# Grid weights and decay read from PSUM, and the mixer's wide VectorE operations in four pieces of 256 columns

**Trace summary.** One profiled execution on the slowest core, in us unless ns is written; L12 is line 12 of the kernel. 1 busy time (PEld: TensorE's weight loads), 2 busy tenths in 40 slices (PEclk: granted clock), 3 DMA queues, 4 the chain that ended last, 5 costly groups with the idle time before them and its releaser, 6 DMA issues.

```text
span 3729.2 us, 33872 instructions
## 1 busy us (share of the span) xinstructions
PE 2549.7 (68%) x10680; PEld 1648.7 (44%) x10680; DVE 2323.3 (62%) x3092; ACT 1343.0 (36%) x2326; POOL 2145.8 (58%) x2052
## 2 busy tenths in 40 slices
PE   2556767676586757758676675757667675776788
PEld 2434445444454445434444443434445443444443
DVE  3655767575576757657675666757657675666661
ACT  1323333343333324323342333324333342433364
POOL 5564666566476656656566475646657566566600
PEclk6778888888798888879887897878878888888899
DMA  4232323323233232322323232222322323232300
GB/s 142 75 96 72 96 84 89 88 87 100 74 88 92 87 91 86 98 80 79 93 84 98 72 103 77 85 86 86 94 85 82 92 85 98 81 86 82 84 10 11
DMA packets 139226, 314.68 MB, mean 84 GB/s; under 512 B 68912, under 2 KB 69296, under 8 KB 134960
## 3 DMA queue, kind: packets, MB, share of 16 engines
q0 software_dynamic: 98304, 268.57, 25.0%
q1 hardware_dynamic: 40880, 45.58, 3.7%
HBM read 305.62 MB, written 8.40 MB: 84 GB/s over the span
## 4 chain that ended last, share of the span: by engine, by line
DVE 35%; another core or an unknown queue 31%; PE 16%; issue 12%; ACT 5%; DVEq 0%; DMA 0%; ACTq 0%; SPq 0%
DVE weighed L1044 8%; PE work_ps L472 5%; DVE scores L1079 4%; PE points_ps L513 3%; DVE products L1072 3%; DVE scores L1059 3%; DVE products L1056 2%; PE work_ps L494 2%; PE work_ps L573 2%; PE kv_ps L525 1%; PE work_ps L603 1%; DVE state_p L1117 1%; DVE state_q L1114 1%; DVE state_o L1104 1%
## 5 line engine op out<-in xcount | busy, mean ns | idle before, releaser
L457 POOL DMA_INDIRECT gathered<-pixels,index x2048 | 2145.6, 1048 | 1401.4 <-DVE weighed L1044 732.0
L707 ACT ACTIVATE sampled_t<-points_ps 128x512 f32<-128x512 f32 x256 | 153.3, 599 | 1456.8 <-remote 858.2
L525 PE MATMUL kv_ps<-kv_sb,sampled_t 128*128 128x256 f32 x2048 | 513.0, 405 | 206.9 <-issue 166.9
L513 PE MATMUL points_ps<-c_sb,weighed 128*128 128x128 f32 x4096 | 540.4, 289 | 139.7 <-DVE weighed L1044 126.4
L513 PEld LDWEIGHTS points_ps<-c_sb,weighed 128*128 128x128 f32 x4096 | 503.9, 151 | 253.6 <-DVE weighed L1044 162.1
L1044 DVE TENSOR_TENSOR weighed<-gathered,mix 128x1024 f32<-128x1024 f32 x512 | 600.2, 1213 | 8.2 <-remote 6.5
L525 PEld LDWEIGHTS kv_ps<-kv_sb,sampled_t 128*128 128x128 f32 x2048 | 407.0, 203 | 305.9 <-issue 199.2
L1056 DVE TENSOR_TENSOR products<-kv_ps,queries 128x1024 f32<-128x1024 f32 x128 | 156.1, 1219 | 448.2 <-remote 417.8
L472 PE MATMUL work_ps<-hn,w_sb 128*128 128x512 f32 x544 | 316.1, 705 | 159.5 <-ACT wide L772 106.6
L1072 DVE TENSOR_TENSOR products<-kv_ps,probs 128x1024 f32<-128x1024 f32 x128 | 156.2, 1220 | 368.1 <-ACT probs L712 350.3
L603 PE MATMUL work_ps<-nm,w_sb 128*128 128x512 f32 x544 | 283.0, 602 | 8.3 <-DVE xm L1207 6.0
(11 more groups left out here) (167 smaller groups left out, 3308.9 us busy)
## 6 DMA issues: line engine op xcount, KB each, us to landing
grid_px<-grid SPq DMA_DIRECT2D x32, 1024.0 KB
gathered<-pixels,index POOLq DMA_INDIRECT x2048
out<-rm SPq DMA_DIRECT2D x32, 256.0 KB
w_sb<-weights SPq DMA_DIRECT2D x1, 1984.0 KB, 8.9
moe_hidden<-consts SPq DMA_DIRECT2D x1, 512.0 KB, 9.8
attended<-cls SPq DMA_DIRECT2D x1, 512.0 KB, 11.5
c_sb<-consts SPq DMA_DIRECT2D x1, 192.0 KB, 5.1
w_sb<-weights SPq DMA_DIRECT2D x1, 192.0 KB, 5.1
```

The costliest lines, as they stand in the source:

```text
L457: pool.indirect_dma_start(gathered[:, n % RING, k * PATCH:(k + 1) * PATCH], None, pixels, bass.IndirectOffsetOnAxis(ap=index[:, n // TILES ...
L513: mm = pe.matmul(points_ps[:, j * P:(j + 1) * P], weighed[:, n % 2, at:at + 2 * C], ident, is_transpose=True, start=(q == 0), stop=(q == 3))
L525: mm = pe.matmul(kv_ps[:, 2 * (n % 2) + j // 2, (j % 2) * 2 * P:(j % 2 + 1) * 2 * P], sampled_t[:, n % 2, j, :], kv_sb[:, :], start=True, ...
```

**Starting point.**

- median of 3 runs: 2934.29 us
- the profiled execution, its span: 3729.2 us
- PE (TensorE matmul) busy: 2549.7 us, 68%
- DVE (VectorE) busy: 2323.3 us, 62%, 3092 instructions
- ACT (ScalarE) busy: 1343.0 us, 36%
- POOL (GpSimd) busy: 2145.8 us, 58%, 2052 instructions
- DMA: 84 GB/s over the span
- first gather starts / last starts: 27.2 us / 3546.5 us

**Reference program.**

```python
# 1. deformable attention over 1024 queries (a 32 x 32 grid) per image
q_feat  = bilinear_sample(feature_map, grid)                 # 4 corners, fixed weights
off     = (gelu(layer_norm(q_feat @ W_o1 + b)) @ W_o2 + b) * 4
sampled = bilinear_sample(feature_map, ref + off)            # 8 points x 4 corners per query, data-dependent
keys, values = sampled @ W_k.T, sampled @ W_v.T
out = softmax(q . k / sqrt(dh)) @ v                          # per query: 8 heads over 8 points
h = concat([cls, out])
# 2. an RWKV-like mixer, one recurrence along the 1025 tokens
def step(p, q, o, k, v):
    no = max(o, u + k); y = (e^(o-no) p + e^(u+k-no) v) / (e^(o-no) q + e^(u+k-no))
    no2 = max(w + o, k); p, q, o = e^(w+o-no2) p + e^(k-no2) v, e^(w+o-no2) q + e^(k-no2), no2
x = x + (sigmoid(h @ Wr) * y) @ Wo ; x = x + sigmoid(h2 @ Wr_ffn) * (relu(h2 @ Wk_ffn)^2 @ Wv_ffn)
# 3. a mixture of 32 experts, the one with the largest logit is taken
h = h + relu(relu(h @ W1[i] + b1[i]) @ W2[i] + b2[i])
```

**Patch.** It has three parts, all in VectorE's program.

1. `mix` is no longer doubled and takes 256 columns of a PSUM bank now called `tables`. The multiplication that writes it, which was at the end of `commit_points`, is a stage `commit_mix` of its own: behind the weighing of the last tile that reads the old values, in slot 14 (second image) and slot 30 (first image of the next pair), where it was in slots 2 and 18. It waits for that weighing. `index` is written where it was.
2. The half bank that this frees holds the grid weights (32 columns) and the decay (1 column), copied there once. `grid_corners` and the scan of `running_max` read them from PSUM instead of SBUF.
3. The fourteen wide instructions of the mixer, the scan of `running_max` among them, are four of 256 columns each. The scans hand the state on from piece to piece, so `running_max` and `running_sums` interleave their pieces with others.

```diff
+PIECES = 4
+PIECE = NQ // PIECES
+MIX_AT = (30, 14)
...
-        mix = ctx.enter_context(nc.psum_tensor("mix", [P, 2, TILES, HEADS, 4], F32))
+        tables = ctx.enter_context(nc.psum_tensor("tables", [P, 512], F32))
+        mix = tables[:, 0:4 * TILES * HEADS].rearrange("p (t h q) -> p t h q", t=TILES, h=HEADS)
+        grid_wt = tables[:, T_GRID:T_GRID + 4 * TILES]
+        decay_row = tables[:, T_DECAY:T_DECAY + 1]
...
-                wt = s_sb[:, S_GW:S_GW + 4 * TILES].unsqueeze(2).broadcast_to([P, 4 * TILES, C])
+                wt = grid_wt.unsqueeze(2).broadcast_to([P, 4 * TILES, C])
                 dve.tensor_tensor(px, px, wt, ALU.mult).then_inc(grid_weighed.sem, 1)
...
+            def commit_mix(it, b):
+                dve.wait_ge(weighted.sem, weighted.at(it, TILES * b))
+                wt = mix.rearrange("p t h (y x) -> p (t h) y x", y=2)
                 for y in range(2):
...
-                step(dve.tensor_tensor_scan(state_o[:, 1:NQ + 1], decay[:, 0:1].broadcast_to([P, NQ]), xc[:, :],
-                                            state_o[:, 0:1], ALU.add, ALU.max))
-                dve.scalar_tensor_tensor(hn[:, :], xc[:, :], decay[:, 1:2], state_o[:, 0:NQ],
-                                         ALU.add, ALU.subtract).then_inc(diff_ready.sem, 1)
+                for c in range(PIECES):
+                    n = mark(dve.tensor_tensor_scan(state_o[:, piece(c, 1)], decay_row.broadcast_to([P, PIECE]),
+                                                    xc[:, piece(c)], state_o[:, c * PIECE:c * PIECE + 1],
+                                                    ALU.add, ALU.max))
+                    if c > 0:
+                        mark(diff(c - 1))
+                    after(n)
+                diff(PIECES - 1).then_inc(diff_ready.sem, 1)
...
-                mark(dve.tensor_tensor_scan(state_q[:, 1:NQ + 1], wide[:, 2, :], wide[:, 3, :],
-                                            state_q[:, 0:1], ALU.mult, ALU.add))
-                after(n)
-                step(dve.tensor_tensor_scan(state_p[:, 1:NQ + 1], wide[:, 2, :], xc[:, :],
-                                            state_p[:, 0:1], ALU.mult, ALU.add))
+                for c in range(PIECES):
+                    first = slice(c * PIECE, c * PIECE + 1)
+                    n = mark(dve.tensor_tensor_scan(state_q[:, piece(c, 1)], wide[:, 2, piece(c)], wide[:, 3, piece(c)],
+                                                    state_q[:, first], ALU.mult, ALU.add))
+                    after(m if c else scaled[c])
+                    m = mark(dve.tensor_tensor_scan(state_p[:, piece(c, 1)], wide[:, 2, piece(c)], xc[:, piece(c)],
+                                                    state_p[:, first], ALU.mult, ALU.add))
+                    after(n)
+                after(m)
...
-                dve.tensor_tensor(hn[:, :], hn[:, :], relu_r[:, :], ALU.add).then_inc(quotient_exp_arg.sem, 1)
+                for c in range(PIECES):
+                    last = dve.tensor_tensor(hn[:, piece(c)], hn[:, piece(c)], relu_r[:, piece(c)], ALU.add)
+                last.then_inc(quotient_exp_arg.sem, 1)
```

More of the change, by code:

```diff
@@ L51 @@
 N_SHAPE_VECTORS = S_RANK + EXPERTS
+T_GRID = 4 * TILES * HEADS
+T_DECAY = T_GRID + 4 * TILES
 SLOTS = 4 * (2 * TILES) // 2
@@ L332, in cols, with piece @@
             return slice(h * HALF, (h + 1) * HALF)
+        def piece(c, shift=0):
+            return slice(c * PIECE + shift, (c + 1) * PIECE + shift)
         def corners_of(s):
@@ L949, in fold_weights @@
                 step(dve.tensor_scalar(decay[:, 1:2], v_sb[:, V_U:V_U + 1], 1.0 / SEQ, None, ALU.mult))
+                step(dve.tensor_copy(decay_row, decay[:, 0:1]))
                 step(dve.tensor_tensor(decay[:, 2:3], decay[:, 0:1], decay[:, 1:2], ALU.add))
@@ L1030, in commit_points @@
                 ins.then_inc(mix_ready.sem, 1)
-                dve.wait_ge(index_ready.sem, index_ready.at(it, b + 1))
-                step(dve.tensor_scalar(image_base[:, :], image_base[:, :], float(IMAGE_ROWS), None, ALU.add))
             def weigh(it, n):
@@ L1041, in weigh @@
                 g, to = corners_of(s), weighed_of(n)
-                wt = mix[:, b, t, :, :].rearrange("p (j e) q -> p j e q", e=2)
+                wt = mix[:, t, :, :].rearrange("p (j e) q -> p j e q", e=2)
                 for e in range(2):
@@ L1103, in running_max, with diff @@
                 dve.wait_ge(gate_r_ready.sem, gate_r_ready.at(it, 2))
-                step(dve.tensor_tensor_scan(state_o[:, 1:NQ + 1], decay[:, 0:1].broadcast_to([P, NQ]), xc[:, :],
-                                            state_o[:, 0:1], ALU.add, ALU.max))
-                dve.scalar_tensor_tensor(hn[:, :], xc[:, :], decay[:, 1:2], state_o[:, 0:NQ],
-                                         ALU.add, ALU.subtract).then_inc(diff_ready.sem, 1)
+                def diff(c):
+                    return dve.scalar_tensor_tensor(hn[:, piece(c)], xc[:, piece(c)], decay[:, 1:2], state_o[:, piece(c)],
+                                                    ALU.add, ALU.subtract)
+                for c in range(PIECES):
[6 more added lines that the diff above has]
+                diff(PIECES - 1).then_inc(diff_ready.sem, 1)
             def running_sums(it):
@@ L1112, in running_sums @@
                 dve.wait_ge(update_gates.sem, update_gates.at(it, 1))
-                n = mark(dve.tensor_tensor(xc[:, :], wide[:, 3, :], rs1[:, :], ALU.mult))
-                mark(dve.tensor_tensor_scan(state_q[:, 1:NQ + 1], wide[:, 2, :], wide[:, 3, :],
-                                            state_q[:, 0:1], ALU.mult, ALU.add))
-                after(n)
-                step(dve.tensor_tensor_scan(state_p[:, 1:NQ + 1], wide[:, 2, :], xc[:, :],
-                                            state_p[:, 0:1], ALU.mult, ALU.add))
+                scaled = [mark(dve.tensor_tensor(xc[:, piece(c)], wide[:, 3, piece(c)], rs1[:, piece(c)], ALU.mult))
+                          for c in range(PIECES)]
@@ L1120, in mixed_sums @@
+                after(m)
             def mixed_sums(it):
                 dve.wait_ge(output_gates.sem, output_gates.at(it, 1))
-                a = mark(dve.tensor_tensor(hn[:, :], wide[:, 0, :], state_q[:, 0:NQ], ALU.mult))
-                b = mark(dve.tensor_tensor(rs1[:, :], wide[:, 1, :], rs1[:, :], ALU.mult))
-                c = mark(dve.tensor_tensor(wide[:, 0, :], wide[:, 0, :], state_p[:, 0:NQ], ALU.mult))
-                after(a)
-                d = mark(dve.tensor_tensor(hn[:, :], hn[:, :], wide[:, 1, :], ALU.add))
@@ L1128, in mixed_sums @@
-                after(c)
-                mark(dve.tensor_tensor(wide[:, 0, :], wide[:, 0, :], rs1[:, :], ALU.add))
+                for c in range(PIECES):
+                    a = mark(dve.tensor_tensor(hn[:, piece(c)], wide[:, 0, piece(c)], state_q[:, piece(c)], ALU.mult))
+                for c in range(PIECES):
+                    mark(dve.tensor_tensor(rs1[:, piece(c)], wide[:, 1, piece(c)], rs1[:, piece(c)], ALU.mult))
+                for c in range(PIECES):
+                    b = mark(dve.tensor_tensor(wide[:, 0, piece(c)], wide[:, 0, piece(c)], state_p[:, piece(c)], ALU.mult))
@@ L1130, in mixed_sums @@
+                after(a)
+                for c in range(PIECES):
+                    d = mark(dve.tensor_tensor(hn[:, piece(c)], hn[:, piece(c)], wide[:, 1, piece(c)], ALU.add))
+                after(b)
+                for c in range(PIECES):
+                    mark(dve.tensor_tensor(wide[:, 0, piece(c)], wide[:, 0, piece(c)], rs1[:, piece(c)], ALU.add))
                 after(d)
-                dve.scalar_tensor_tensor(hn[:, :], rs2[:, :], 1.0, hn[:, :],
-                                         ALU.add, ALU.mult).then_inc(quotient_log_arg.sem, 1)
+                for c in range(PIECES):
+                    last = dve.scalar_tensor_tensor(hn[:, piece(c)], rs2[:, piece(c)], 1.0, hn[:, piece(c)],
+                                                    ALU.add, ALU.mult)
@@ L1135, in mixed_exponent @@
+                last.then_inc(quotient_log_arg.sem, 1)
             def mixed_exponent(it):
                 dve.wait_ge(quotient_log.sem, quotient_log.at(it, 1))
-                dve.tensor_tensor(hn[:, :], hn[:, :], relu_r[:, :], ALU.add).then_inc(quotient_exp_arg.sem, 1)
+                for c in range(PIECES):
+                    last = dve.tensor_tensor(hn[:, piece(c)], hn[:, piece(c)], relu_r[:, piece(c)], ALU.add)
+                last.then_inc(quotient_exp_arg.sem, 1)
             def mixed(it):
@@ L1141, in mixed @@
                 dve.wait_ge(quotient.sem, quotient.at(it, 1))
-                dve.tensor_tensor(wide[:, 0, :], wide[:, 0, :], hn[:, :], ALU.mult).then_inc(mixed_ready.sem, 1)
+                for c in range(PIECES):
+                    last = dve.tensor_tensor(wide[:, 0, piece(c)], wide[:, 0, piece(c)], hn[:, piece(c)], ALU.mult)
+                last.then_inc(mixed_ready.sem, 1)
                 if isinstance(it, int) and it == 0:
```

(10 more changed lines are left out.)

3 lines of the change are left out of this document (2 added, 1 removed).

**Forecast.** GpSimd's stream of 2048 gathers was taken as the bound. Grid -45, mixer -93, last mixer turn +3.6 and coupling +15 make -119, so the median 2934.3 becomes 2815 us; range 2768 to 2900.

**After the run.** Change in run time: -4.4%.

The changed kernel takes 2804.03 us (median of 4 runs, 2803.6 to 2806.25) against 2932.99 for the kernel before (4 runs, 2930.71 to 2934.55): ratio 0.9563, 95% interval 0.9549 to 0.9576, 4.4% faster. The forecast was 2815.

A forecast was written before the change was run, and what follows sets the result against it.

The forecast's parts named there:

- GpSimd's stream is the bound: GpSimd's 2048 gathers set the time, about 172.6 us a pair; VectorE and TensorE are near, not at it.
- The gain on GpSimd: Gather lengthening saved on GpSimd: 45 us at the grid multiplies and 93 in the mixer, 138 together.
- the first scan: Scan of `running_max`: it lengthens gathers by 1.92 us a pair, the same in all 16 pairs.
- the grid multiply: `grid_corners`: each of 32 multiplies holds one gather, taken as 1.4 us, 45 in all; with PSUM weights nothing remains.
- What stays: Gather lengthening left after the change: 3.0 us a pair in the mixer, plus 22 us under shorter operations.
- The mixed sums: Mixer stage: gathers lose 2.56 us a pair before; pieces lasting 8.3 us meet 6 requests and leave 1.0.
- the three single products: Mixer's three single wide operations, cut in pieces: 0.6 us a pair of gather waiting is left.
- The pieces let a gather in: VectorE pieces in the mixer: a waiting gather waits for one piece only, about 0.17 us, 0.25 for scan pieces.
- The chance of 0.05: Rival, pieces keep the port: a gather waits until the series of pieces ends, 2986 us; chance 0.05.
- VectorE's cost: Cutting into pieces adds 3.6 us a pair (3 to 5) on VectorE, hidden beside GpSimd; 61 us if VectorE bound.
- Coupling and the last mixer turn: The chain beside GpSimd costs 15 us (0 to 64); pieces behind the last gather are not hidden, +3.6.
- The profile's span: Profiled execution: with the same halts its span would stay or grow by up to 60 us, 3730 to 3790.

The follow-up runs named there:

- nine extra operations: Changed kernel plus nine VectorE multiplications of 1024 columns a pair, result unused, one input in PSUM: 2840.11 us, ratio 0.9663.
- the repeat: The kernel before, unchanged, timed and profiled once more: 2937.24 us, ratio 0.9996.
- experiment 4: Changed kernel plus unused VectorE multiplications a pair: three with one input in PSUM 2810.05 us, three with both in SBUF 2822.09, nine with one in PSUM 2840.11.
- the pieces alone: Changed kernel with grid weights and decay read from SBUF as before, wide operations and scans still in four pieces: 2851.54 us, ratio 0.9704.

**Why the prediction was right.**

- *GpSimd's stream is the bound.* Shown. In every profile but the halted one and that with nine extra operations GpSimd's idle time is 649 to 651 us, and the span moves with its busy time: 2938.3 at 2121.1, 2893.8 at 2078.9, 2846.5 at 2025.5, 2801.7 at 1983.0, 2954.2 at 2129.7. The prediction read this out of a profile with 761 us of halts, by taking them off; the repeat without halts has a span of 2938.3 where that gave 2968. That difference of 30 is 2145.6 - 2121.1 = 24.5 of lengthening that the halted execution had more, 14 of its longer tail (181.7 against 167.5) and 1 before the first gather, less 10 by which the gaps exceed 614. The slack beside GpSimd was put at 10 us a pair or more; in the trace without halts VectorE waits 20 a pair for gathers to land.
- *The gain on GpSimd.* 138 us were forecast, and 2121.1 - 1983.0 = 138 were measured. Two errors cancel in it. The losses before were put at 208 and are 184 without halts: the first scan at 31 and not 15, the grid multiply at 45 and not 28 to 35. What stays was put at 22 + 48 = 70 and is 1983.0 - 1937.4 = 46: the shorter operations keep their 22, but the pieces cost 24 and not 48. The mixed sums lose 8.5 where 16 were forecast (0.1 us a gather, not 0.17), the three single products 5 for 10, the sums with their product 8 for 18, since 3 in 4 of the gathers that begin under their scan pieces lose less than 0.05 us. So the hit on 138, and with it 2815 against 2804, is partly luck.
- *The pieces let a gather in.* Right at 256 columns but for one gather; the handovers of the earlier trace rows, between instructions of 1024 columns, were no evidence for other sizes, and at 128 they fail. The chance of 0.05 was given to a mechanism that exists one step of size away. That 256 columns lie on the good side of it was shown by no row when the size was chosen, and was luck.
- *VectorE's cost.* Forecast 61 us; measured 2385.7 - 2328.2 = 57.5 against the kernel before without halts (its page has VectorE busy 2328.2 us). A piece takes 0.417 us (0.424 forecast), a scan's 0.72 to 0.75 (0.71). That it is hidden is shown by experiment 4.
- *Coupling and the last mixer turn.* 15 + 3.6 were taken off, and this was too much. Between the two profiles without halts GpSimd's busy time falls by 138.1 us and the span by 136.6; the 1.5 between them is the tail, 167.5 before and 169.1 after, and coupling cost nothing. The timed runs gained 129 and not 137, but the kernel before took 2933.0 beside the changed kernel and 2937.4 beside its own repeat, and the repeat's profiled execution was 3 us above that, which is most of the difference.
- *The profile's span.* It was said not to fall if the halts came again. They did not, so this was not tested.

**What to carry to other kernels.**

GpSimd's indirect gathers wait for VectorE instructions that read two SBUF tensors, and this is paid in full where GpSimd is the bound: look at the longest gather against the median, then at what VectorE runs at that moment. An operand in PSUM takes the hold away; cutting the instruction shortens it, but back-to-back pieces can hold a gather until the whole series ends, always in the mixed sums at 128 columns and now and then even at 256. So the size must be tried and the longest gather read again. A long wait at fixed places of a single profile should be checked by a second profile before it is explained.

**What the runs showed that was not expected.**

- Back-to-back VectorE pieces of 128 columns with two SBUF inputs (0.20 us from start to start) held one gather a pair for 8.2 us; pieces of 256 columns (0.34 us) let nearly every one in at a piece's end, and the few that were held longer lost about 0.5. What decides stays open. Where in a piece the gather begins has a part in it: in the mixed sums with 128 columns the 16 that were held began 0.19 to 0.20 us behind the start of a piece, and those that got in 0.03 to 0.15 behind one. But it doesn't decide alone, since in `mixed` gathers were held that began 0.02 to 0.04 behind.
- The two streams fall into step: gathers every 1.25 us between multiplications every 1.25 us lost nothing after the first, and in each pair the same gather loses the same 1.0 or 0.1 us. A mean over random phases, or a row from an execution with another alignment, was therefore wrong for single terms by a factor of about two.
- Two executions in the study were far longer than the rest. The first profile took 27% more, with halts of up to 23 us that no other profile shows. Of the four executions of the pieces alone one took 3460.72 us at a granted clock of 0.651, against 2851 us at 0.942; it is not in the ratio and has no profile. The cause of both stays open.
